# Attention and feed-forward layer on eight cores: the orders of work at both ends of attention, one store, and the banks of two W1 steps are changed

### What does this kernel compute?

```python
# per batch element: T = 2048 tokens, D = 1024, 8 heads of 256, latent rank 64, hidden 4096
q = x @ Wq.T;  lat = x @ Wkv_down.T            # lat is [T, 64]
k = lat @ Wk_up.T;  v = lat @ Wv_up.T
attn = softmax(q k^T / 16);  out = (attn v) @ Wo.T
x = layernorm(x + out)                          # z1
lt = x[1:17];  even = lt[::2];  odd = lt[1::2]
m1 = outer(even[:4], odd[:4]) as [4096, 1024];  m2 = outer(even[4:], odd[4:]) as [1024, 4096]
h = gelu(x @ (W1 + scale * m1).T + b1)
y = h @ (W2 + scale * m2).T + b2
return layernorm(x + y)
```

### What was edited?

At attention's start, the first score waits for fewer of the last projections; the bias of the first three query blocks is made before the last projection is evicted, and that of the fourth during units 1 to 4; the projection stage's tiles are placed in another order, so that those still in use don't lie under tiles loaded first. At attention's end, both splits of the last z chunk move behind the split of W1 step 1; on the transfer queue the load of the last z chunk and of W1 steps 2 and 3 come ahead of the last query block's x rows and of half of the third block's stores; VectorE adds more residuals ahead of the fold of W1 step 4. The last query block's normalised rows are stored at step 5 in place of 6. The second token block's first two W1 steps are accumulated in psOa and psOb in place of psHb and psHa, and wait for the last additions from these instead of for the layer norm's statistics; step 34's split moves ahead of the gelu of step 32. The same work is done throughout.

```diff
--- before.py
+++ after.py
...
     QS = sb(es_kv, "QS", [128, H * T], F32R, "right")
+    A1, A2, wkvA, wkvB, kvf, sqk, xf, xA = (the same tiles, now the first ones after QS)
+    sqp = sb(es_p, "sqp", [128, 512], F32R, "right")
     qpm = sb(es_p, "qpm", [2, 16], F32, "right")
...
     def h_bank(k):
-        return psH[(k + k // HCN) % 2]
+        return psO[k % 2] if HCN <= k < HCN + 2 else psH[(k + k // HCN) % 2]
...
@@ sync_program @@
+        e.wait_ge(v_ub, 4)
         load_xqb(0, 0)
         load_xqb(0, 1)
...
                 if r == 60:
                     store_z1(NQB - 2, 0)
-                if r == 62:
-                    load_xqb(NQB - 1, 0)
-                    store_z1(NQB - 2, 1)
         load_z(0, DC - 1)
+        load_w1(2)
         move_u(NQB * H - 1)
-        load_w1(2)
         spread_r(4 * NQB - 1)
+        load_w1(3)
+        load_xqb(NQB - 1, 0)
+        store_z1(NQB - 2, 1)
         load_xqb(NQB - 1, 1)
...
-                if k + 3 < NTB * HCN:
+                if 0 < k < NTB * HCN - 3:
                     load_w1(k + 3)
...
+                if k == 5:
+                    store_z1(NQB - 1, 0)
+                    store_z1(NQB - 1, 1)
                 if k == 6:
                     load_w2(3)
-                    store_z1(NQB - 1, 0)
-                    store_z1(NQB - 1, 1)
...
@@ tensor_program @@
+        def spread_bias(part, bank, n0, n1):
+            e.wait_ge(v_u, 2 * part + 2)
+            if part == 0:
+                e.wait_ge(v_vt, 4)
+            idb = idn[:]
+            for par in range(2):
+                row = bass.AP(tensor=idb.tensor, offset=idb.offset + par, ap=[[128, 2], [0, 128]])
+                mm = e.matmul(bank[:, par * 16 + n0:par * 16 + n1], row, qpm[:, n0:n1], start=True, stop=True)
+            mm.then_inc(pe_ub)
...
                 if n > 0:
                     q_norm(n - 1)
+                if n == 15:
+                    spread_bias(0, P[5], 0, 12)
...
-        q_norm(15)
-        e.wait_ge(v_u, 2)
...     (the four bias matmuls on all 16 columns, now spread_bias)
         def scores(u):
...
             if u == 0:
                 e.wait_ge(v_kB, 8)
+                e.wait_ge(a_qq, 42)
+                e.wait_ge(v_q2, 28)
+            if u == 1:
                 e.wait_ge(a_qq, 48)
-                e.wait_ge(v_km, 1)
+                e.wait_ge(v_q2, 32)
+            if u % 64 == 0:
                 for p in range(4):
-                    e.wait_ge(s_q2[p], 128)
-                e.wait_ge(v_ub, 2)
+                    e.wait_ge(s_q2[p], 32 * (qi + 1))
...
         scores(0)
+        q_norm(15)
         scores(1)
...
+            if u == 3:
+                spread_bias(1, P[6], 12, 16)
...
-                if tb > 0 and hc == 0:
+                if tb > 0 and hc < 2:
+                    e.wait_ge(v_r2, NG * DC * tb - 1 + hc)
+                if tb > 0 and hc == 2:
                     e.wait_ge(v_var, 2 * tb)
-                if tb > 0 and hc == 1:
+                if tb > 0 and hc == 3:
                     e.wait_ge(v_ln2, 4 * DC * (tb - 1) + 2 * DC)
...
@@ vector_program @@
+        def half_sums(part, n0, n1):      (the two operations on qpm, on columns n0 to n1)
+        def bias_evict(part, bank, n0, n1):      (the two evictions into Ub and Ubc, on these columns)
...
                 if n + 4 < 16:
                     split_x(n + 4)
+                if n == 15:
+                    bias_evict(0, P[5], 0, 12)
                 q_second(n)
...
                     e.reduce_max(kpm[:, tb:tb + 1], P[6 + (5 * tb + 1) % 2][0:2, :], axis=AX.X).then_inc(v_nm)
-        q_max(15)
...
+                    if tb == NQB - 1:
+                        e.wait_ge(v_nm, 17)
+                        e.reduce_max(kmx[:], kpm[:], axis=AX.X).then_inc(v_km)
+                        e.wait_ge(v_km, 1)
+                        half_sums(0, 0, 12)
...
+            if u == 1:
+                q_max(15)
+                e.wait_ge(v_nm, 20)
+                half_sums(1, 12, 16)
+            if u == 4:
+                bias_evict(1, P[6], 12, 16)
...
         split_w1(0)
-        split_z(0, DC - 1)
         fold_w1(1, 0)
         fold_w1(1, 1)
         recip(4 * NQB - 1)
         split_w1(1)
+        split_z(0, DC - 1)
         fold_w1(2, 0)
...
+                if k == HCN:
+                    split_w1(k + 2)
                 split_h(k)
...
-                if k + 3 < NTB * HCN and not split_late(k):
+                if k + 3 < NTB * HCN and not split_late(k) and k != 1:
                     fold_w1(k + 3, 0)
-                if k + 2 < NTB * HCN and not split_late(k):
+                if k + 2 < NTB * HCN and not split_late(k) and k != HCN:
                     split_w1(k + 2)
                 if k == 1:
                     residual(NQB - 1, 2)
+                    residual(NQB - 1, 3)
+                    fold_w1(4, 0)
+                    residual(NQB - 1, 4)
                 if k + 3 < NTB * HCN and not split_late(k):
                     fold_w1(k + 3, 1)
...
@@ scalar_program @@
+            if u == 64 * (NQB - 1):
+                e.wait_ge(v_ub, 4)
...
         split_w1(0)
-        split_z(0, DC - 1)
         outer_w1(1, 0)
         evict_u(NQB * H - 1)
         outer_w1(1, 1)
         split_w1(1)
+        split_z(0, DC - 1)
         outer_w1(2, 0)
...
+                if k == HCN:
+                    split_w1(k + 2)
                 gelu(k)
```

More of the change, by code:

```diff
@@ L242, in build_nc @@
     QS = sb(es_kv, "QS", [128, H * T], F32R, "right")
+    A1 = sb(es_p, "A1", [128, DC * 512], F32R, "right")
+    A2 = sb(es_p, "A2", [128, DC * 512], F32R, "right")
+    wkvA = sb(es_p, "wkvA", [128, DC * 128], F32R, "right")
+    wkvB = sb(es_p, "wkvB", [128, DC * 128], F32R, "right")
+    kvf = sb(es_p, "kvf", [64, 512], F32, "right")
+    sqk = sb(es_p, "sqk", [128, 512], F32R, "right")
+    xf = sb(es_p, "xf", [128, 3 * 1024], F32, "right")
+    xA = sb(es_p, "xA", [128, 2 * DC * 512], F32R, "right")
+    sqp = sb(es_p, "sqp", [128, 512], F32R, "right")
     qpm = sb(es_p, "qpm", [2, 16], F32, "right")
@@ L250, in build_nc @@
     q2st = sb(es_p, "q2st", [128, 4 * 512], F32R, "right")
-    A1 = sb(es_p, "A1", [128, DC * 512], F32R, "right")
-    A2 = sb(es_p, "A2", [128, DC * 512], F32R, "right")
-    xA = sb(es_p, "xA", [128, 2 * DC * 512], F32R, "right")
     xB = sb(es_p, "xB", [128, 2 * DC * 512], F32R, "right")
[L255 to L260, removed]
     P = [ps(es_p, f"P{'abcdefgh'[i]}", [128, 512]) for i in range(8)]
@@ L998, in q_max, with half_sums, bias_evict @@
             e.reduce_max(qpm[:, n:n + 1], P[6 + norm_index(n) % 2][0:2, :], axis=AX.X).then_inc(v_nm)
+        def half_sums(part, n0, n1):
+            q = qpm[:, n0:n1]
+            e.tensor_scalar(q, q, kmx[:, 0:1], 0.5, op0=ALU.add, op1=ALU.mult).then_inc(v_u)
+            e.wait_ge(v_u, 2 * part + 1)
+            e.tensor_scalar_min(q, q, U_CLAMP).then_inc(v_u)
+        def bias_evict(part, bank, n0, n1):
+            b3 = bank[:, 0:32].rearrange("p (a n) -> p a n", n=16)[:, :, n0:n1]
+            e.wait_ge(pe_ub, part + 1)
+            e.tensor_scalar_mul(Ub[:].rearrange("p (a n) -> p a n", n=16)[:, :, n0:n1], b3, -1.0).then_inc(v_ub)
+            e.tensor_scalar(Ubc[:].rearrange("p (a n) -> p a n", n=16)[:, :, n0:n1], b3, -1.0, -LN_CS,
+                            op0=ALU.mult, op1=ALU.add).then_inc(v_ub)
         for tb in range(NQB):
@@ L1276, in vector_program @@
                 if k == 1:
-                    for d in range(3, DC):
+                    for d in range(5, DC):
                         residual(NQB - 1, d)
```

### What did one profiled run look like?

One profiled execution on the slowest core, in us unless ns is written; L12 is line 12 of the kernel. 1 busy time (PEld: TensorE's weight loads), 2 busy tenths in 40 slices (PEclk: granted clock), 3 DMA queues, 4 the chain that ended last, 5 costly groups with the idle time before them and its releaser, 6 DMA issues.

```text
span 1743.8 us, 23313 instructions; the slowest of 8 cores (1725.6 to 1743.8 us)
## 1 busy us (share of the span) xinstructions
PE 1644.6 (94%) x6672; PEld 1194.6 (69%) x6672; DVE 1207.9 (69%) x1428; ACT 1164.8 (67%) x2016; POOL 2.5 (0%) x7
## 2 busy tenths in 40 slices
PE   6998999998998997898999999999899999999996
PEld 2675555654654654577888888886678888888874
DVE  2677889889889895366655675586855675567467
ACT  1656879889888896375665566577675566556453
POOL 0000000000000000000000000000000000000000
PEclk9998999999999998999999999999999999999998
DMA  8545320003104135242533333272162333233112
GB/s 246 140 104 138 99 71 13 22 17 99 33 16 129 48 83 142 78 117 60 104 103 87 97 106 91 73 188 58 48 173 87 89 114 95 83 90 105 32 55 97
DMA packets 82661, 158.21 MB, mean 91 GB/s; under 512 B 19028, under 2 KB 27236, under 8 KB 82536
## 3 DMA queue, kind: packets, MB, share of 16 engines
q1 hardware_dynamic: 80232, 152.53, 31.9%
q10 hardware_dynamic: 2304, 4.20, 0.8%
HBM read 131.36 MB, written 16.88 MB: 85 GB/s over the span
## 4 chain that ended last, share of the span: by engine, by line
PE 79%; DVE 6%; ACT 5%; issue 4%; DMA 3%; SPq 1%; ACTq 0%; DVEq 0%
PE psHa L872 12%; PE psHb L872 12%; PE psOb L888 11%; PE psOa L888 11%; PE psSb L750 3%; PE psSa L750 3%; PE psUb L762 3%; PE psUa L762 3%; PE psUa L763 3%; PE psUb L763 3%; PE psYb L805 2%; PE psYa L801 2%; DVE eB L1127 1%; ACT xr L1470 1%; DMA w1f<-w1p 1%
## 5 line engine op out<-in xcount | busy, mean ns | idle before, releaser
L1127 DVE SCALAR_TENSOR_TENSOR eB<-eA,xr 128x1024 fp32r<-128x1024 f32 x256 | 311.1, 1223 | 39.7 <-ACT eA L1474 20.0
L872 PE MATMUL psHb<-zt,w1m 128*128 128x512 f32 x1024 | 245.4, 397 | 7.0 <-DVE w1m L1114 4.2
L872 PE MATMUL psHa<-zt,w1m 128*128 128x512 f32 x1024 | 245.2, 396 | 2.7 <-DVE r L1245 1.8
L1176 DVE SCALAR_TENSOR_TENSOR ht<-ht,hf 128x1024 fp32r<-128x1024 f32 x64 | 78.4, 1225 | 235.0 <-ACT ht L1544 235.0
L872 PEld LDWEIGHTS psHb<-zt,w1m 128*128 128x128 f32 x1024 | 193.4, 189 | 54.7 <-issue 9.0
L872 PEld LDWEIGHTS psHa<-zt,w1m 128*128 128x128 f32 x1024 | 193.5, 189 | 49.9 <-issue 4.2
L1514 ACT ACTIVATE hf<-evb,z1cols 128x128 f32<-128x128 f32 x500 | 158.5, 388 | 20.7 <-DVE ht L1176 20.7
L1447 ACT ACTIVATE w1t<-evb,z1cols 128x128 f32<-128x128 f32 x512 | 163.0, 390 | 12.6 <-DVE w1f L1110 12.4
L1470 ACT ACTIVATE xr<-psSa,Ub 128x1024 f32<-128x1024 f32 x128 | 143.5, 1121 | 37.2 <-PE psSa L750 35.4
L888 PE MATMUL psOa<-ht,w2A 128*128 128x512 f32 x480 | 152.4, 399 | 5.2 <-DVE r L1188 5.2
L1470 ACT ACTIVATE xr<-psSb,Ub 128x1024 f32<-128x1024 f32 x128 | 143.4, 1120 | 19.8 <-PE psSb L750 14.0
(11 more groups left out here) (213 smaller groups left out, 2667.1 us busy)
## 6 DMA issues: line engine op xcount, KB each, us to landing
w1f<-w1p SPq DMA_DIRECT2D x64, 512.0 KB, 4.2
w2f<-w2p SPq DMA_DIRECT2D x128, 256.0 KB, 2.7
wqs<-wq SPq DMA_DIRECT2D x16, 512.0 KB, 8.8
xf<-xT SPq DMA_DIRECT2D x16, 512.0 KB, 5.5
wos<-woT SPq DMA_DIRECT2D x16, 512.0 KB, 3.8
xqb<-xT SPq DMA_DIRECT2D x32, 256.0 KB, 4.8
z1d<-xqb SPq DMA_DIRECT2D x32, 256.0 KB, 4.8
zt<-z1d SPq DMA_DIRECT2D x16, 512.0 KB, 6.2
```

What stands on the lines that cost most here:

```text
L872: mm = e.matmul(half_(h_bank(k), half), w, half_(z_(c, second), half), start=(c == 0 and second == 0), stop=(c == DC - 1 and second == 1))
L1127: e.scalar_tensor_tensor(eB[:, ss], eA[:, ss], -(CS - 1.0), xr[:, ss], op0=ALU.mult, op1=ALU.add).then_inc(v_eb)
L1176: e.scalar_tensor_tensor(h_(n % 8, 1), h_(n % 8, 0), -(CS - 1.0), hf[:], op0=ALU.mult, op1=ALU.add).then_inc(v_h)
```

### How long did it take before?

| | |
|---|---|
| median of 3 runs | 1747.53 us (1741.3 to 1918.39) |
| profiled execution: its own time, span of the slowest core | 1745.35 us, 1743.8 us |
| TensorE busy | 1644.6 us, 94% |
| VectorE, ScalarE busy | 1207.9 us (69%), 1164.8 us (67%) |
| mean DMA rate | 91 GB/s |
| projection ends, attention's first score | 133.9 us, 141.4 us |
| attention ends and first W1 step starts | 671 us |
| first W2 step | 776.6 us |
| second token block's first W1 step | 1225 us |

### What was predicted before the run?

TensorE, busy for 94% of the span, was taken to bound the kernel; 5.5 + 8 + 5 + 3.5 = 22 us off about 1745 gave 1723 us, range 1711 to 1737.

### Faster or slower?

Faster: a run takes 1.1% less time than it did.

The changed kernel takes 1725.21 us (median, 1723.76 to 1726.61) against 1744.95 us for the kernel before in the same session; the ratio is 0.9891, 95% interval 0.9869 to 0.9913. That is 1.1% or about 19 us less; 1723 us had been forecast.

What follows compares the result with a forecast made beforehand.

Steps and rivals of the forecast that it cites:

- The store: Before the first W2 additions: a 5.2 us wait behind the store step 6 issues goes if issued a step earlier; 5 us.
- Attention's start: Last projection's norm to first score, 7.5 us: earlier bias lets the score follow at once, its exponential still waits; 5.5 us.
- the prediction's 7.5 us: At attention's start: time said to pass from the last projection's norm to the first score.
- Attention's end: TensorE's waits of 4.2 us for step 1's split weights and 6.6 us for a residual; 8 us taken.
- I give back 3 us and take 8 us: At attention's end: 3 us given back for later x rows and residual 4 behind step 4's fold, leaving 8 us.
- the late x rows: Last x rows delay residuals, first layer norm and its store by 25 to 30 us, TensorE idle; about 1753 us.
- The second token block: Layer norm waits of 2.8 and 1.8 us go; VectorE's centring and scaling can hold up next weights; 3.5 us.

### Why was the prediction right, and which terms were off?

The kernel became about 19 us faster (1744.95 to 1725.21 us) because TensorE, which was busy for 94% of the span and sets the time, waited less at four separate places. No one of them makes the result: with one part undone at a time, the mean of eight cores lost 4.1 us for the store, 4.2 us for the orders at attention's end, 4.3 us for its start, and 3.1 us ahead of the second token block for the two banks. That is 15.7 us together, and between the two kernels TensorE's last matmul ends 15.6 us earlier in the mean of the cores (about 16 us, counted from the end of the projections). Each part acted in its own stretch and left the others as they were, to 0.5 us; only the banks also moved the stretch behind theirs, by 0.7 us. The new order of tiles and the earlier split of W1 step 34 were in every run, so what they are worth by themselves is not shown.

The forecast summed four gains to 22 us. Measured between the two kernels in the mean of the cores they are 16.8 us; the time still came out within 2 us of the 1723 us forecast, because the slowest core gained more than the mean, of which the forecast did not speak. So the places and causes were right, and the closeness of the number is partly luck.

- The store (forecast 5 us, measured 5.2 us between the kernels). Behind the gelu of W1 step 7 ScalarE writes part of that step's result where the normalised rows lie, so the gelu waits for their store, and the third W2 step waits behind it. At step 6 the eight stores stood in the transfer queue behind the load of W2 step 3. Issued at step 5 they landed in time. This part can also explain why the slowest core gained more than the mean: the stretch took 31.2 to 37.4 us over the cores before, and 29.3 to 30.3 us after, and with the store put back alone the time rose by about 8 us (to 1733.65 us), twice what the stretch grew by in the mean.
- Attention's start (forecast 5.5 us, measured 4.3 us). The first score comes 6.7 us earlier (the prediction's 7.5 us were counted from a norm right behind the last projection, which is that of the projection before it), but the second still needs the last projection's second part from VectorE, and VectorE makes the rest of the bias between the first units. The first units give 2.4 us back; by the seventh unit all of that is gone, and what is left is kept to the end.
- Attention's end (forecast 8 us, measured 4.6 us between the kernels). This is the term that failed. The step was "I give back 3 us and take 8 us": that the output projection's old wait of 6.6 us, on the slowest core of before, would shrink to about 3 us. The part ahead of the output projection was right or better (4.8 us, for 4.2 us expected). The wait inside it did not shrink: from its start to W1 step 2 it took 22.0 us before and 22.2 us after. Before, VectorE stood ahead of residual 0 for the load of W1 step 3; now it stands ahead of residual 4 for the load of step 4. The mechanism was named in the prediction, and its price was mis-sized: TensorE's wait is 4.8 us in the mean of the cores before and after (3 to 7.3 us over the cores after), and with the matmuls behind it, which run at a lower clock at first, it costs 7.2 us, by the 22.2 us less the 15 us that the 64 matmuls need at 0.233 us each. With the fold of step 4 moved behind the last residual, and no transfer moved, the stretch fell to 15.8 us and the kernel to 1719.16 us (ratio 0.9833, interval 0.9763 to 0.9903). So nearly all of this wait was VectorE's own order, and the late x rows, which the prediction gave as the strongest way to a slower kernel, cost TensorE 0.8 us in the mean (15.8 us less 15 us) and 3.6 us at most, on one core.
- The second token block (forecast 3.5 us, measured 2.7 us between the kernels). Step 32 came 3.3 us earlier, and step 33 followed it 1.7 us sooner, as the wait for the layer norm's centring went and the matmuls of step 32 no longer ran at a lower clock behind a wait. Of these 5.0 us 2.4 us were lost again up to step 40, 1.9 us of them at step 35, whose weights VectorE now splits too late (a wait of 1.7 us on each core, none before). The prediction named this loss. The banks bring it, since TensorE comes to step 35 earlier: with the old banks put back alone, step 35 waited 0.8 us at most. Steps 32 to 40 were no shorter then (93.5 us, against 92.8 us with the new banks and 92.1 us before), because from the start of step 32 to that of 33 it took 1.7 us longer again (granted clock 0.70 on core 7).

The load of step 4 was late in part for a reason that the transfer queue shows. Rows of the changed kernel's queue (core 7; start, duration, issuing line):

```profile
673.09 2.69 SPq L474 DMA_DIRECT2D z1d<-xqb  x4
681.24 1.76 SPq L468 DMA_DIRECT2D xqb<-xT  x4
683.10 1.79 SPq L593 DMA_DIRECT2D evb<-evd  x4
684.98 1.19 SPq L514 DMA_DIRECT2D w1f<-w1p  x2
```

SyncE issued nothing between 675.8 and 681.2 us: the x rows go into the buffer that the stores read, so their load waits for the stores to land, and all that comes behind in SyncE's program waits too. The Trainium skill says in "DMA: Bandwidth & Descriptors", section "Anatomy of one DMA — SWDGE (gpsimd) path", that a semaphore wait happens on the issuing sequencer and not in the DMA engines. These rows agree: the W1 load did not depend on the stores, and was issued only at 684.98 us, behind them. The queue is not the whole of it. The load needs the buffer that VectorE's split of W1 step 2 still read until 679.27 us (core 7):

```profile
678.04 1.23 DVE L1143 SCALAR_TENSOR_TENSOR w1m<-w1f,w1m 128x1024 fp32r<-128x1024 f32 x1 [0.21 <-ACT w1m L1498]
```

So the order in the queue cost it 5.7 us at most; the rest of the time until VectorE could add it at 695.47 us is the load's own 10.33 us.

### What carries over to other kernels?

When a wait is taken off an engine that works in a fixed order, look for the next instruction in that order with an operand that arrives late, and price it with the landing time of its transfer at the new place in the queue: here a 6.6 us wait came back as one of 6.7 us on the same core, and moving one addition behind four others took nearly all of it away (0.25 us on that core). When several waits on one engine are far apart in time, their gains add up, and a table of stretches over all cores shows each of them where the total time is too noisy. An early start of a stage is worth the first result's gain less what the second still waits for, here 4.3 of 6.7 us.

### What did the runs show of the hardware?

- A W1 load of 512 KB takes 4.2 us from issue to landing in the median over the kernel before, but took 9.11 us at attention's end before the change and 6.23 us (core 3) and 10.33 us (core 7) after, with stores and x rows on the way:

```profile
684.98 10.33 DMA w1f<-w1p
```

- A wait costs TensorE more than its length. Stretches of the changed kernel (core 3) behind the 3.56 us wait; the columns are length, busy time of PE, PEld, DVE, ACT and POOL, granted clock as a share of the full one, DMA share and GB/s:

```profile
700.00:706.00 6.00, 5.12 (x17) 4.12 (x18) 2.72 (x5) 2.32 (x6) 0.00 (x0) 0.72 0.01 3
706.00:713.00 7.00, 7.00 (x32) 5.63 (x31) 0.69 (x1) 0.00 (x0) 0.00 (x0) 1.00 0.01 2
```

The granted clock is a mean of the two levels, 1.2 and 2.4 GHz: 0.72 of the full one behind the wait, and the full one later. The first matmuls behind the wait come every 0.43 us, and later ones every 0.23 us. In the mean of the cores the 4.8 us wait cost 7.2 us.
